# Two transformer layers on one core: the first normalisation is split by batch

### What is the reference?

```python
def _layernorm(x, axis=-1, eps=1e-05):
    m = jnp.mean(x, axis=axis, keepdims=True)
    v = jnp.var(x, axis=axis, keepdims=True)
    return (x - m) / jnp.sqrt(v + eps)

def _L0_attn_ref(x, W_Q, W_K, W_V, W_O, b_Q, b_K, b_V, b_O):   # x: 2 batches x 512 x 256; 16 heads of 128
    q = jnp.einsum('bpd,hde->bphe', x, W_Q) + b_Q
    k = jnp.einsum('bpd,hde->bphe', x, W_K) + b_K
    v = jnp.einsum('bpd,hde->bphe', x, W_V) + b_V
    scores = jnp.einsum('bqhe,bkhe->bhqk', q, k) / ATTN_SCALE
    scores = jnp.where(causal, scores, IGNORE)
    attn = jax.nn.softmax(scores, axis=-1)
    z = jnp.einsum('bkhe,bhqk->bqhe', v, attn)
    out = jnp.einsum('bqhe,hed->bqd', z, W_O) + b_O

xn = _layernorm(x, axis=-1)
x = x + _L0_attn_ref(xn, ...) + _L0_ffn_ref(xn, ...)
xn = _layernorm(x, axis=-1)
x = x + _L1_attn_ref(xn, ...) + _L1_ffn_ref(xn, ...)
```

### What does the change do?

x is loaded as two halves as before, but the first head's q and k weights and three small constants go between the halves, and the mask and the output bias come after the second half. Batch 0 is normalised, turned and split first. On each of the three engines concerned, the rest of batch 1's turning and splitting moves behind that engine's slot 0; VectorE takes batch 1's statistics and normalises its rows ahead of its slot 0.

```diff
+        X_LOADS = (16, 16 * 3)
         def norm_vector(dve, n):
             for h in range(BATCH):
                 for r in (2 * h, 2 * h + 1):
                     if n == 0:
-                        dve.wait_ge(s_x[h], 16)
+                        dve.wait_ge(s_x[h], X_LOADS[h])
...
-                if n == 1 and h == 0:
+                if h == 0:
                     norm_variance(dve, n, 0)
-            if n == 0:
-                norm_variance(dve, n, 0)
+                if n == 0 and h == 0:
+                    norm_rows(dve, n, 0)
+                    norm_lo(dve, n, 0)
             norm_variance(dve, n, 1)
-            norm_rows(dve, n, 0)
             if n == 1:
+                norm_rows(dve, n, 0)
                 norm_lo(dve, n, 0)
             norm_rows(dve, n, 1)
-            if n == 0:
-                norm_lo(dve, n, 0)
...
-        consts = [(ident, "ident"), (mask, "mask"), (bias_qkv, "bias_qkv"),
-                  (scale0, "scale0")]
-        N_CONST = len(consts) + 1
+        consts = [(scale0, "scale0"), (ident, "ident"), (bias_qkv, "bias_qkv")]
+        N_CONST = len(consts)
...
+            x_load(0)
+            qk_load(sp, 0, 0)
             for dst, name in consts:
                 sp.dma_start(dst[:], a[name]).then_inc(s_const, 16)
-            sp.dma_start(bo_row[:], a["b_o"].broadcast_to((P, D))).then_inc(s_const, 16)
+            x_load(1)
+            sp.dma_start(mask[:], a["mask"]).then_inc(s_x[1], 16)
+            sp.dma_start(bo_row[:], a["b_o"].broadcast_to((P, D))).then_inc(s_x[1], 16)
             attn_loads(sp, 0, first=True)
...
         def _(pe):
             norm_tensor(pe, 0, 0)
-            norm_tensor(pe, 0, 1)
-            pe.wait_ge(s_xnl, 4)
+            pe.wait_ge(s_xnl, 2)
             for u in range(UNITS):
+                if u == GROUP:
+                    pe.wait_ge(s_xnl, 4)
                 attn_tensor_slot(pe, 0, u, first=True)
+                if u == 0:
+                    norm_tensor(pe, 0, 1)
...
         def _(act):
-            norm_scalar(act, 0)
+            norm_scalar(act, 0, halves=(0,))
             norm_hi(act, 0, 0)
-            norm_hi(act, 0, 1)
+            norm_scalar(act, 0, halves=(1,))
             act.wait_ge(s_bk, 1)
             for u in range(UNITS):
                 attn_scalar_slot(act, 0, u, first=True)
+                if u == 0:
+                    norm_hi(act, 0, 1)
...
         def _(dve):
             norm_vector(dve, 0)
-            norm_lo(dve, 0, 1)
             dve.wait_ge(s_const, 16 * N_CONST)
...
             for u in range(UNITS):
                 attn_vector_slot(dve, 0, u, first=True)
+                if u == 0:
+                    norm_lo(dve, 0, 1)
```

More of the change, by code:

```diff
@@ L142, in norm_vector, with norm_scalar @@
                         nc.vector.bn_stats(stats[:, t, :], X[:, t, :]).then_inc(s_stats, 1)
-                if n == 1 and h == 0:
+                if h == 0:
                     norm_variance(dve, n, 0)
-            if n == 0:
-                norm_variance(dve, n, 0)
+                if n == 0 and h == 0:
+                    norm_rows(dve, n, 0)
+                    norm_lo(dve, n, 0)
             norm_variance(dve, n, 1)
-            norm_rows(dve, n, 0)
             if n == 1:
+                norm_rows(dve, n, 0)
                 norm_lo(dve, n, 0)
             norm_rows(dve, n, 1)
-            if n == 0:
-                norm_lo(dve, n, 0)
-        def norm_scalar(act, n):
-            for h in range(BATCH):
+        def norm_scalar(act, n, halves=range(BATCH)):
+            for h in halves:
                 tiles = slice(QT * h, QT * (h + 1))
@@ L547, in attn_pool_late, with qk_load @@
                         split_qk(pool, g + 1, 2, base + 10)
+        def qk_load(sp, g, h):
+            sp.dma_start(wqk_raw[:, h, :, :, :].rearrange("p a c e -> p (a c e)"),
+                         a["w_qk"][bass.ds(GROUP * g + h, 1), :, :].rearrange("o p n -> p (o n)")).then_inc(s_wqk_raw[h], 16)
         def attn_loads(sp, g, first=False):
@@ L552, in attn_loads @@
                     sp.wait_ge(s_wqk, GROUP * (g - 1) + h + 1)
-                sp.dma_start(wqk_raw[:, h, :, :, :].rearrange("p a c e -> p (a c e)"),
-                             a["w_qk"][bass.ds(GROUP * g + h, 1), :, :].rearrange("o p n -> p (o n)")).then_inc(s_wqk_raw[h], 16)
+                if not first or h > 0:
+                    qk_load(sp, g, h)
                 if h == 1:
@@ L1777, in _, with x_load @@
         def _(sp):
-            for b in range(BATCH):
+            def x_load(b):
                 sp.dma_start(X[:, QT * b:QT * (b + 1), :], a["x"][:, QT * b:QT * (b + 1), :]).then_inc(s_x[b], 16)
+            x_load(0)
+            qk_load(sp, 0, 0)
             for dst, name in consts:
                 sp.dma_start(dst[:], a[name]).then_inc(s_const, 16)
-            sp.dma_start(bo_row[:], a["b_o"].broadcast_to((P, D))).then_inc(s_const, 16)
+            x_load(1)
+            sp.dma_start(mask[:], a["mask"]).then_inc(s_x[1], 16)
+            sp.dma_start(bo_row[:], a["b_o"].broadcast_to((P, D))).then_inc(s_x[1], 16)
             attn_loads(sp, 0, first=True)
```

### What did one profiled run look like?

The page is one execution under the profiler, slowest core; times in us unless marked ns, Lnnn a source line. Parts: engine busy times, 40 slices in busy tenths (PEclk is TensorE's granted clock), DMA queues, the critical chain, the costliest instruction groups (busy, mean ns, idle before and its releaser), DMA issues.

```text
span 761.7 us, 12818 instructions
## 1 busy us (share of the span) xinstructions
PE 700.8 (92%) x3809; PEld 539.1 (71%) x3812; DVE 473.1 (62%) x1163; ACT 371.1 (49%) x770; POOL 320.9 (42%) x399
## 2 busy tenths in 40 slices
PE   3989999999999999999999996799989978999996
PEld 2678888889888888989776665765333327677775
DVE  6567566675767577674657857976878836333333
ACT  2566465564656466562546652803666671122221
POOL 4656572466426483343224471802000001466663
PEclk9999999999999999999999998965999998999999
DMA  6101010011003000000055610351342000011111
GB/s 218 43 14 38 19 56 1 1 43 58 14 1 100 6 1 0 0 0 1 4 198 190 204 63 0 56 96 41 57 71 44 1 21 1 20 41 40 40 41 61
DMA packets 22421, 36.28 MB, mean 48 GB/s; under 512 B 5697, under 2 KB 12609, under 8 KB 22369
## 3 DMA queue, kind: packets, MB, share of 16 engines
q1 hardware_dynamic: 22368, 35.70, 17.0%
HBM read 28.21 MB, written 1.11 MB: 38 GB/s over the span
## 4 chain that ended last, share of the span: by engine, by line
PE 59%; issue 13%; DVE 11%; POOL 8%; ACT 5%; DMA 1%; SPq 1%; POOLq 0%; DVEq 0%; ACTq 0%
PE bank L332 8%; PE bank L1591 7%; PE bank L1639 5%; PE bank L684 4%; PE bank L1287 3%; PE bank L1267 3%; DVE farena L1365 3%; PE bank L294 2%; DVE bank L406 2%; PE bank L263 2%; PE bank L1255 2%; PE bank L676 2%; ACT rarena L384 2%; PE bank L677 2%; POOL farena L499 2%
## 5 line engine op out<-in xcount | busy, mean ns | idle before, releaser
L499 POOL TENSOR_TENSOR farena<-farena,small 128x128 f32<-128x128 f32 (+3 forms) x128 | 91.4, 720 | 171.2 <-DVE small L427 168.8
L361 ACT ACTIVATE farena<-bank,small 128x128 f32<-128x128 f32 (+3 forms) x128 | 67.6, 528 | 108.9 <-DVE small L406 108.1
L1365 DVE TENSOR_REDUCE farena<-bank 128x1 f32<-128x512 f32 x128 | 80.3, 684 | 25.9 <-PE bank L1267 25.8
L332 PE MATMUL bank<-xnT_hi,rarena 128*128 128x512 f32 x256 | 82.9, 406 | 1.5 <-DVE xnT_lo L125 1.4
L1338 ACT ACTIVATE farena<-bank 128x1024 f32<-128x1024 f32 x64 | 62.6, 1021 | 34.4 <-PE bank L1255 34.4
L354 ACT ACTIVATE rarena<-bank 128x512 fp32r<-128x512 f32 (+3 forms) x128 | 55.7, 435 | 39.0 <-PE bank L294 38.7
L413 DVE TENSOR_TENSOR rarena<-bank,rarena 128x512 fp32r<-128x512 f32 (+3 forms) x128 | 62.2, 486 | 5.0 <-ACT rarena L354 4.4
L406 DVE CUSTOM_DVE_ANT_0 bank<-bank,mask 128x128 f32<-128x128 f32 (+3 forms) x128 | 62.9, 491 | 1.3 <-PE bank L310 0.6
L438 DVE SCALAR_TENSOR_TENSOR rarena<-bank,small,rarena 128x512 fp32r<-128x512 f32 x64 | 47.7, 745 | 21.2 <-ACT rarena L384 21.2
L294 PE MATMUL bank<-ident,farena 128*128 128x128 f32 x320 | 56.5, 275 | 0.0
L1747 DVE TENSOR_TENSOR farena<-bank,farena 128x512 f32<-128x512 f32 x22 | 15.2, 691 | 65.4 <-PE bank L1591 65.4
(11 more groups left out here) (211 smaller groups left out, 1824.6 us busy)
## 6 DMA issues: line engine op xcount, KB each, us to landing
rarena<-routed SPq DMA_DIRECT2D x16, 512.0 KB, 3.8
rarena<-rarena SPq DMA_DIRECT2D x96, 64.0 KB, 2.3
farena<-in_m_chunk SPq DMA_DIRECT2D x33, 128.0 KB, 2.0
farena<-in_w_qk SPq DMA_DIRECT2D x16, 256.0 KB, 2.7
farena<-in_m_expert SPq DMA_DIRECT2D x16, 192.0 KB, 2.7
farena<-in_w_v SPq DMA_DIRECT2D x4, 512.0 KB, 3.2
farena<-in_w_o SPq DMA_DIRECT2D x4, 512.0 KB, 3.3
X<-in_x SPq DMA_DIRECT2D x2, 512.0 KB, 4.6
```

Source lines behind the costliest of these rows:

```text
L332: mm = nc.tensor.matmul(out, lhs, rhs, start=(m == 0), stop=(m == len(terms) - 1))
L361: nc.scalar.activation(prob[:, uu % 4, tri(i):tri(i) + w], score_bank[i % 2][:, 0:w], ACT.Exp, bias=neg_max[:, i:i + 1], scale=-1.0, accum ...
L499: nc.gpsimd.tensor_tensor(p, p, row_inv[:, uu % 2, i:i + 1].broadcast_to((P, (i + 1) * P)), ALU.mult).then_inc(s_prob, 1)
L1365: nc.vector.tensor_reduce(L1b["row_max"][:, q % 2, i, 2 * (n // QT % 2) + j:2 * (n // QT % 2) + j + 1], turn_bank("score", 2 * n + j), X_AXIS,
```

### How fast was the old version?

| What | Value |
|---|---|
| Time, median of 3 runs (range) | 764.81 us (763.0 to 766.83) |
| Time of the profiled execution | 763.58 us |
| Its span in the trace | 761.7 us |
| PE busy in the span | 700.8 us (92%) |
| PE share of the chain that ended last | 59% |
| PE busy from 0 to 8 us | 0.00 us |
| PE busy from 8 to 16 us | 4.40 us |
| PE busy from 16 to 24 us | 7.32 us |
| PE busy from 24 to 32 us | 7.07 us |
| POOL busy from 8 to 16 us | 6.11 us |
| POOL busy from 16 to 24 us | 7.61 us |

### What did the forecast say?

The start was taken as bound by the first head's weights and GpSimd's splits before v: 2.5 us gained, 2.2 us taken back by transposes, some 0.3 us left, 764.8 - 0.3 = 764.5 us. Predicted 764.4 us, range 761.6 to 766.8 us.

### Faster or slower?

Slower: a run takes 0.55% more time than it did.

The changed kernel takes 769.29 us (median of 13 runs, 767.4 to 771.11) against 764.86 us for the kernel before (median of 13 runs, 763.0 to 769.45). The ratio is 1.0055 with a 95% interval of 1.0037 to 1.0072: about 4.2 us slower. The profiled execution took 769.77 us with a span of 767.9 us.

What follows compares the result with a forecast made beforehand.

Steps and rivals of the forecast that it cites:

- q would start near 12 us: TensorE's first q projection, with batch 1's rows off its path, starts near 12 us, about 4.4 us earlier.
- weights and constants come forward: At the kernel's start, with five issues ahead of the loads, GpSimd starts splitting near 7.0 us, 2.5 us earlier.
- v could therefore start near 18.9 us: Slot 0's v projection, after GpSimd's unchanged 11.8 us of splitting, starts near 18.9 us and ends near 20.6 us.
- turning batch 1 takes back 2.2 us: Between v and unit 0's first scores, two groups of four transposes, 1.12 us each, put the scores near 22.8 us.
- The way to slower that the prediction named: Reordered loads keep GpSimd's weights late, v stays at 21.44 us, transposes add 2.2 us: 767.0 us; slower by over 0.5%: 0.05.

### Why was the prediction wrong?

The main cause of the loss: in slot 0 the eviction of q (its copy out of the bank that TensorE wrote it into) waits for a bias that VectorE scales only after batch 1's rows, so TensorE idles 5.66 us, and its clock is halved when v at last starts. With the two bias operations (the scaling, and a copy of the first unit's biases) moved ahead of batch 1 the kernel took 766.19 us (1.0030 of the kernel before, instead of 1.0055). With both remedies, this and ten matmuls that only fill TensorE's idle time, it took 764.75 us (1.0002, interval 0.9989 to 1.0014). So wait and clock together are shown to be the cause.

How the loss divides between them rests on the traces alone, and one time speaks against a plain sum: with 22 idle-filling matmuls and the biases left where they were, v ran at full clock and the first exponential of the softmax came 1.75 us earlier than in the changed kernel, yet the kernel took 769.66 us (4 runs, 767.03 to 772.16; 1.0088 of the kernel before). Where that time went is open.

- That q would start near 12 us was right (12.44 us).
- That weights and constants come forward was right: GpSimd started at 6.17 us (7.0 forecast) and ended v's split at 19.58 us (18.8 forecast, 7.0 + 11.8), after waiting 1.62 us for the second head's weights.
- That v could therefore start near 18.9 us is the step that failed. It took GpSimd as v's only condition and gave batch 1's rows on VectorE no price. v also needs a free projection bank; that needs q evicted by ScalarE and VectorE, and q's eviction needs the scaled bias. In the kernel before these two bias operations were out of the way at 16.7 us. In the changed one they stood behind batch 1's rows and ended at 20.80 us, and v started at 22.45 us.
- The rows themselves were longer than before: 4.51 us for four, against 2.79 us. The operation takes 0.41 us at its shortest. While they ran, GpSimd was at its 512-wide splits of 1.04 to 1.28 us, one of them for each row; before, it was at 256-wide operations of 0.61 to 0.77 us. In the kernel before, the rows and the last bias operation read:

```profile
11.00 2.79 DVE L119 TENSOR_SCALAR farena<-X,small 128x256 f32<-128x256 f32 x4
...
16.51 0.17 DVE L1898 COPY small<-bias_qkv 128x3 f32<-128x3 f32 x1
```

- On why they were longer, the Trainium skill, page "SBUF — State Buffer", section "Who interferes with whom", says that VectorE and GpSimd share one pair of ports as an exclusive lock, which a tensor_scalar in a two-port mode can take, and that the later of the two blocks. The rows fit this: 1.13 us each (4.51 / 4) instead of 0.41 us. No run takes GpSimd's work away from beside them, so it is not shown, and the length varies: 3.97 us with the turning moved behind slot 1 and 3.91 us with the 22 added matmuls, where VectorE's order up to there is the same. At 2.79 us v would have started near 20.7 us (22.45 - 1.72), an estimate that no run tries.
- The clock was not in the prediction at all. During the idle time the granted clock fell from 1.00 to 0.50, which is 1.2 instead of 2.4 GHz, and v took 2.94 us instead of 1.64. The Trainium skill, page "TensorE: Matmul & The Clock Gate", section "What's actually happening", says that recent activity sets the level; this fall agrees.
- That turning batch 1 takes back 2.2 us was mis-sized, about twice too large. Eight transposes back to back took 1.03 us at full clock, and what lay on the path was ScalarE's two evictions, 1.07 us. Moved behind slot 1 the turning cost a little over 1 us there, and the kernel was no faster (767.35 us, 1.0057 of the kernel before).
- The way to slower that the prediction named gave the right side and about half of the loss (767.0 us; 769.29 us measured) by the wrong mechanism: late weights. The weights were early, so this is luck.

The sum at the first exponential (28.39 us, against 25.01 us in the kernel before): 1.01 us by v's later start, 1.30 us by its halved clock, 1.07 us by the evictions ahead of it, together 3.38 us, against 4.2 us measured in time (2.8 to 5.5 us by the interval). In the changed kernel's trace another 0.7 us came from 46 us on, where the clock fell again. That it belongs to the loss is not shown: the kernel with both remedies, as fast as the kernel before, has the same fall and the same step (from 0.29 us ahead to 0.43 us behind). The further 2 us by which the two profiled executions part behind 346 us are not claimed for the change: the kernel with both remedies parted there by a similar amount (its gap grew from 0.44 to 2.23 us) while its times equalled those of the kernel before.

### What carries over to other kernels?

When work is moved past a point in an in-order engine's list, look at every small operation that stays behind it and ask who waits for it: here 0.4 us of bias work, moved behind 4.5 us of rows, held three engines. For a start time, write down all conditions of the instruction, the free bank and its eviction as well as the data, and take the latest. And an idle stretch of TensorE can have a second price, the halved clock of what follows.

### What was not expected of the hardware?

- The clock can fall after TensorE has started again. With the bias operations moved alone it idled only 1.95 us, the first four matmuls of v took 1.20 us at full clock, and then the eight transposes took 1.91 us where 1.03 us is their time at full clock. The granted clock in this kernel, by stretch (last number but two):

```profile
20.00:22.00 2.00, 1.86 (x7) 1.40 (x8) 0.75 (x2) 0.00 (x0) 1.92 (x3) 0.84 0.64 236
22.00:24.00 2.00, 2.00 (x12) 2.00 (x10) 1.10 (x2) 1.38 (x3) 0.10 (x1) 0.50 0.30 109
```

- The second fall did not follow from the amount of idle time alone. From 42 to 46 us TensorE was busy 1.93 us in the changed kernel (0.76 + 1.17), and the clock fell to 0.50 right behind; with the turning moved behind slot 1 it was busy 1.98 us in the same stretch (0.69 + 1.29), and the clock stayed at 1.00. All seven traces, that of the kernel before too, show TensorE idle for 2.02 to 2.06 us at this step, and the clock fell behind it in four of them. What decides was not tried.
